# Keys by a scratch in memory and a block turn on VectorE, with the stages around it dealt out over VectorE's light steps

## The chip, the cores and the metric

The kernel runs on one core of one Trainium2 chip. The time is the device time of one execution in microseconds; the profile is one execution taken by the hardware profiler. The engines are called as in the profile: PE (TensorE), PEld (its weight loads), DVE (VectorE), ACT (ScalarE), POOL (GpSimd), SP (SyncE, which here issues DMAs).

## What is computed

The reference is one layer on x of 16 sequences x 256 steps x 512 channels: a recurrent attention over the steps (WKV, with the normed x as keys and `ctx_2048` as values), then a mixture of experts beside a shared MLP, each added with a gate.

```python
x = x + tanh(g_xattn) * wkv(time_decay, time_first, k=layernorm(x), v=ctx_2048)   # a scan over the 256 steps
h = layernorm(x)
shared = (silu(h @ Wgate) * (h @ Wup)) @ Wdown          # 512 -> 2 x 1408 -> 512, all 4096 tokens
routed = sum over each token's 2 best of 8 experts       # 512 -> 2 x 352 -> 512, capacity 1280 per expert
x = x + tanh(g_ffn) * (routed + shared)
```

## The kernel before

The 4096 tokens are 32 tiles of 128; two tiles (k = 0 and 1, one sequence) are a unit, and there are 16 units. The shared MLP runs unit by unit in 11 steps (`JT`): in step s PE makes one block of 128 hidden channels for the 256 tokens (`up_pair`, 24 matmuls into a ring of three banks `PU`, L1024) and one block of the down product of the unit before (`down_block`, 6 matmuls, L1057). ACT takes silu (L834) and a float16 copy (L850), DVE the product of gate and up (`hidden`, L1311), POOL the low half of a two-part float16 split (`hidden_lo`, L634). The ring `srng` holds three blocks, so PE's block n waits for DVE's product of block n - 3. The units 13 to 15 hold their down products back until after the routed part; units 2 to 11 are a hardware loop of two units a turn. After the last unit (about 770 us) come the routed experts, with PE, DMA and the other engines on other work, which the change doesn't touch.

The attention of later units is threaded into these steps. Channels must lie on the partitions and steps along the free axis for the scan, so keys and values are turned. The table `STAGE_AT` gives, for each stage, a step for the unit's two tiles, counted from the step at which PE starts on that unit's own MLP: `"norm_k": (-19, -13)` means that the first tile's norm stands 19 steps ahead, the second's 13. Taken modulo 11 it is the step of the unit that is running. Each engine has its own instruction order, written out by `unit(u)`, which walks the steps and asks `tiles_at(stage, u, s)` what is due; engines meet only through semaphores.

The stages of one tile c, with their engine: `stats_x` (DVE L1229, L1231: mean and variance of x; POOL `inv_std`, L579 to L583: 1/std), `norm_k` (ACT L798: normed x into the one buffer `kbuf`; waits until the tile before is turned), `turn_k` (PE, four 128x128 transposes into the PSUM bank `PT`, L948, ahead of the step's matmuls; waits for `norm_k` and until `PT` is read by `add_y` of the tile two before), `exp_k` (ACT L804, due with `turn_k`), `factors` (POOL L595, L599), `turn_v` (values into `PR`; on PE for the first two units, `PE_TURNED`, and from then by DVE, L1264), `den` (DVE L1247 to L1257), `num` (DVE L1269, L1271), `divide` (DVE L1276, a reciprocal of 128x512, and L1279), `turn_y` (PE, L948 again, back into `PT`), `add_y` (DVE L1284 and the statistics of the sum), `norm_x2` (ACT L813, L814), `split_x` (DVE L1293), then on SP `turn_and_store` (a transposing DMA into `xT`, L422, and a store of xhl, L424) and the load of x for two units on (L399), `logits` (PE L993), `choose` (DVE L1298 to L1305). Routing of four tiles runs on DVE in steps 5 and 7 of even units and 7 and 9 of odd ones (L1383 to L1425).

DVE turns values in blocks of 32x32 only. So `load_ctx` (L406) reads a tile of values from DRAM in an order that already has the blocks in their places: four DMAs of 64 KB, each in runs of 32 numbers, 128 bytes; DVE then turns within the blocks. SP's instructions stand in order, and a wait holds up all that stands behind it. In the first unit SP also starts a store of zeros into `moe_d` (L471) and loads of the shared weights (L412, L415), and a POOL split of them (L624) stands in the start-up.

Of the kernel before, what the change touches and what calls it, by code (L numbers as in the profile page):

```python
# [9 lines left out]
P = 128  # L10
# [42 lines left out]
SQ = 32  # L53
# [1 line left out]
HTILES = HELD * UT  # L55
SP_N = 3
LOOP = (1, 6)
STAGE_AT = {
    "stats_x": (-21, -16),
    "norm_k": (-19, -13),  # L60
    "turn_k": (-18, -12),
    "factors": (-16, -10),
    "turn_v": (-16, -10),
    "den": (-14, -9),
    "num": (-13, -8),
    "divide": (-12, -7),
# [64 lines left out]
LAST = [Route(GROUPS - 1, 14 * (GROUPS - 1), TILES - GT, UT, 0), Route(GROUPS, 14 * (GROUPS - 1) + 12, TILES - UT, UT, UT)]  # L131


def tiles_at(stage, u, s):
    return [(u.shift(-(o // JT)), k) for k, o in enumerate(STAGE_AT[stage])
            if o % JT == s and u.shift(-(o // JT)).exists()]


def key(u, s):
# [3 lines left out]
def build(nc, x, ctx_in, g_x, g_f, t_decay, t_first, router, w_ug, w_dn, s_ug, s_dn, out):  # L143
    es = ExitStack()
    with es:
# [6 lines left out]
        def sem(name):  # L152
            return es.enter_context(nc.semaphore(name))

        xhl_d = nc.dram_tensor("xhl_d", (NTOK, 2 * D), F16, kind="Internal").ap()
        moe_d = nc.dram_tensor("moe_d", (NTOK + 4 * P, D), F32, kind="Internal").ap()
        slot_d = nc.dram_tensor("slot_d", (TRASH + TOPK * NTOK, 2), F32, kind="Internal").ap()

        acc = sb("acc", [P, TILES * D], F32)
# [151 lines left out]
        exps = sem("exps"); consts = sem("consts"); rhi = sem("rhi"); rlo = sem("rlo")  # L311
        x_in = [[sem(f"x_in{p}{k}") for k in range(UT)] for p in range(2)]; v_in = [sem(f"v_in{r}") for r in range(2)]
        bn_done = [sem(f"bn{n}") for n in range(2)]; inv_done = [sem(f"inv{n}") for n in range(2)]
        k_norm = sem("k_norm"); k_turned = sem("k_turned"); v_turned = sem("v_turned"); v_used = sem("v_used")
        ek_ready = sem("ek_ready"); k2_ready = sem("k2_ready")
        d_used = sem("d_used"); scanned_d = sem("scanned_d"); summed_d = sem("summed_d"); nd_ready = sem("nd_ready")
# [74 lines left out]
        def _(sp):  # L391
# [5 lines left out]
            def load_x(u, k):  # L397
                c = u.tile(k)
                sp.dma_start(acc_tile(c), x_rows[bass.ds(c * P, P), :]).then_inc(x_in[u.par][k], 16)  # L399

            def load_ctx(c, r):
                if isinstance(c, int) and c < UT * PE_TURNED:
                    sp.dma_start(ctxb[r], ctx_rows[bass.ds(c * P, P), :]).then_inc(v_in[r], 16)
                else:
                    for q in range(P // SQ):
                        sp.dma_start(ctxb[r][q * SQ:(q + 1) * SQ, :].rearrange("p (k b j) -> p k b j", k=KT, j=SQ),  # L406
                                     ctx_rows[bass.ds(c * P, P), :].rearrange("(b i) (k q j) -> q i k b j", i=SQ, k=KT, j=SQ)[q]
                                     ).then_inc(v_in[r], 16)

            def load_u(m):  # L410
                for g in range(2):
# [36 lines left out]
            def unit(u, first=0):  # L448
                for s in range(first, JT):
                    if s == 1 and not (u.fixed and not 2 <= u.v < FIRST_HELD + 2):  # L450
                        start_sums(u.shift(-2))
                    for v, k in tiles_at("turn_v", u, s):
                        if v.shift(1).exists():
                            wait_alone(v_turned, v.tile(k) + 1)
                            load_ctx(v.tile(k) + 2, k)
                    for m in W_LOAD_AT.get(key(u, s), ()):
                        load_u(m)
                    for v, k in tiles_at("split_x", u, s):
                        turn_and_store(v, k)
                        if v.shift(2).exists():  # L460
                            if u.fixed and u.v in (1, 2):
                                sp.wait_ge(wd_lo, 5 if u.v == 1 and k == 0 else 6 if u.v == 1 else JT)
                                sp.wait_ge(wu_lo, JT)
                            load_x(v.shift(2), k)
                    if key(u, s) in EARLY_LOAD_AT:
                        load_chunk(0, EARLY_LOAD_AT[key(u, s)])
                    for j in D_LOAD_AT.get(key(u, s), ()):
                        load_d(j)
                    if key(u, s) == (0, 7):
                        sp.wait_ge(pmade, PMADE)  # L470
                        sp.dma_start(moe_d[NTOK - HTILES * P:NTOK + 4 * P, :].rearrange("(p a) (b c) -> p (a b) c", p=P, c=P),  # L471
                                     zeros[:, :].unsqueeze(1).to_broadcast([P, (HTILES + 4) * KT, P])).then_inc(moe_started, 16)
# [290 lines left out]
        def _(act):  # L763
# [91 lines left out]
            def unit(u, first=0, also=None):  # L855
                for s in range(first, JT):
                    for v, k in tiles_at("norm_x2", u, s):
                        norm_x2(v, k)
                    for v, k in tiles_at("norm_k", u, s):
                        norm_k(v.tile(k))  # L860
                    for v, k in tiles_at("turn_k", u, s):
                        exp_k(v.tile(k))
                        if v.fixed and v.v == 0 and k == 0:
                            gate_factors()
                    if u.fixed and u.v >= UNITS - 2:
                        if s == (6 if u.v == UNITS - 2 else 1):
                            exp_diff(LAST[u.par])
                    elif u.par == 1 and s == 8 and not (u.fixed and u.v < 0):
                        exp_diff(group_route(u.half))
                    for m in UP_HI_AT.get(key(u, s), ()):  # L870
                        split_up_hi(m)
                    for m in DN_HI_AT.get(key(u, s), ()):
                        split_down_hi(m)
                    if not (u.fixed and u.v < 0):
                        if s > 0:
                            hidden_hi(u, s - 1, buf_of(u))
                        elif not (u.fixed and u.v == 0):
                            hidden_hi(u.shift(-1), JT - 1, u.shift(-1).par)
                        hidden_silu(u, s)
                        if also is not None:  # L880
                            also(s)
# [63 lines left out]
        def _(pe):  # L945
# [116 lines left out]
            def unit(u, first=0):  # L1062
                for s in range(first, JT):
                    for v, k in tiles_at("turn_k", u, s):
                        turn_k(v, k)

                    def attend():
                        for v, k in tiles_at("turn_v", u, s):
                            if v.fixed and v.v < PE_TURNED:
                                turn_v(v, k)  # L1070
                        for v, k in tiles_at("logits", u, s):
                            logits(v, k)
                        if u.fixed and u.v >= UNITS - 2:
                            if s == (7 if u.v == UNITS - 2 else 1):
                                positions(LAST[u.par], TILES - 1 + u.par)
                            if u.v == UNITS - 1 and s == 3:
                                count_all()
                            if u.v == UNITS - 1 and s == 5:
                                place_homes()
                        elif u.par == 1 and s == 8 and not (u.fixed and u.v < 0):  # L1080
                            positions(group_route(u.half), UT * u.v + 3)

                    def attend_late():
                        for v, k in tiles_at("turn_y", u, s):
                            turn_y(v, k)

                    if u.fixed and u.v < 0:
                        attend()
                        attend_late()
                    else:  # L1090
                        if u.fixed and u.v == UNITS - 1 and s == TABLE_AT:
                            turn_table()
                        up_pair(u, s, attend, attend_late)
                    if s > 0 and not (u.fixed and not 1 <= u.v <= FIRST_HELD):
                        down_block(u.shift(-1), s - 1)
                        if s == JT - 1:
                            down_block(u.shift(-1), s)
# [98 lines left out]
        def _(dve):  # L1196
            def wait_alone(s, v):


                dve.wait_ge(s, v)  # L1200
                dve.sem_inc(dve_waits, 1)
# [58 lines left out]
            def turn_v(u, k):  # L1260
# [2 lines left out]
                dve.wait_ge(v_in[k], 64 * (u.v + 1) - 48 * PE_TURNED)  # L1263
                dve.transpose(PR[:, :], ctxb[k]).then_inc(v_turned, 1)  # L1264

            def num(u, k):
                c = u.tile(k)
                v = PR[:, :].rearrange("p (k t) -> p k t", k=KT)
# [163 lines left out]
            def unit(u, first=0, also=None):  # L1432
                for s in range(first, JT):
# [17 lines left out]
                        stats_x(v, k)  # L1451
                    for v, k in tiles_at("split_x", u, s):
                        split_x(v, k)
                    for v, k in tiles_at("divide", u, s):
                        divide(v.tile(k))
                    for v, k in tiles_at("den", u, s):
# [5 lines left out]
                        if v.fixed and v.v == 0 and k == 0:  # L1462
                            gate_table()
                    for v, k in tiles_at("turn_v", u, s):
                        if not (v.fixed and v.v < PE_TURNED):
                            turn_v(v, k)
                    for v, k in tiles_at("choose", u, s):
                        if k == 0:
# [117 lines left out]
```

## Time and profile before

| | before |
|---|---|
| median of 3 runs | 1230.48 us (1228.72 to 1231.92) |
| profiled execution | 1232.66 us, its span 1230.9 us |
| PE busy | 1163.2 us, 94% of the span |
| DVE busy | 682.7 us, 55% |
| POOL busy | 653.7 us, 53% |
| ACT busy | 509.6 us, 41% |
| DMA queue of SP (q1) | 34.3% of 16 engines' span |

Busy shares are over the whole span; the first 770 us are the units with the attention threaded in, the rest is the routed part, in which DVE, ACT and POOL have little to do. A matmul's duration in the rows runs from its issue to its end and overlaps the next one's, so the cost of a group on PE is read from its start to the start of what follows.

### The profile page before, as it was taken

The numbers are of one execution on the slowest core, as the hardware profiler recorded it, in microseconds if no ns is written. First come the engines' busy times: TensorE is split into PE (matmuls) and PEld (weight loads), VectorE is DVE, ScalarE is ACT, GpSimd is POOL, SyncE is SP. The second block draws the span as 40 slices with busy tenths as digits, with TensorE's granted clock in tenths as the row PEclk, the third lists the DMA queues.
The fourth block names the chain that finished last, engine by engine and source line by source line (L and its number), as shares of the span: only waits on it lengthen the run. The fifth ranks groups of instructions, "written<-read, shape, count | busy, mean of one in ns | idle before, by whom it ended". The sixth has DMA issues, their size and how long they took to land. (4 is left out here: it accounts for less than half of the span.)

```text
span 1230.9 us, 25978 instructions
## 1 busy us (share of the span) xinstructions
PE 1163.2 (94%) x8396; PEld 817.2 (66%) x8396; DVE 682.7 (55%) x1357; ACT 509.6 (41%) x915; POOL 653.7 (53%) x754
## 2 busy tenths in 40 slices
PE   1478999999999999999999989999999999999998
PEld 1366777777777777777776767566666666666653
DVE  6776787786786777776777866222222223222112
ACT  5665444443544443544534443333333333333220
POOL 7887457367457457456557542344444444444320
PEclk9998999999999999999999989999999999999999
DMA  8373232232222222222332323999899989997738
GB/s 234 92 206 72 53 70 53 53 69 52 54 66 52 60 61 55 68 49 60 87 69 48 59 65 62 204 178 180 173 169 172 176 171 165 178 169 130 127 50 319
DMA packets 232773, 136.29 MB, mean 111 GB/s; under 512 B 176477, under 2 KB 201077, under 8 KB 232544
## 3 DMA queue, kind: packets, MB, share of 16 engines
q1 hardware_dynamic: 213792, 97.55, 34.3%
q0 software_dynamic: 18048, 37.47, 17.6%
q8 instruction: 51, 0.84, 0.3%
q14 instruction: 50, 0.41, 0.1%
q10 hardware_dynamic: 832, 0.02, 0.0%
HBM read 69.83 MB, written 44.97 MB: 93 GB/s over the span
## 5 line engine op out<-in xcount | busy, mean ns | idle before, releaser
L1024 PE MATMUL PU<-xT,wreg 128*128 128x256 f16 x4224 | 504.5, 276 | 0.4 <-DVE srng L1311 0.4
L1024 PEld LDWEIGHTS PU<-xT,wreg 128*128 128x128 f16 x4224 | 415.1, 99 | 74.8 <-DVE srng L1311 0.7
L753 POOL DMA_INDIRECT moe_d<-wkv,acc x71 | 112.0, 1578 | 217.2 <-ACT wkv L928 214.2
L1131 PE MATMUL PU<-acc,wkv 128*128 x1284 | 214.5, 312 | 0.0
L1057 PE MATMUL PD<-wreg,hreg 128*128 128x512 f16 x858 | 206.4, 379 | 0.0
L634 POOL TENSOR_TENSOR hreg<-srng,hreg 128x256 f16<-128x256 f32 x165 | 134.6, 822 | 73.9 <-ACT hreg L850 72.9
L1131 PEld LDWEIGHTS PU<-acc,wkv 128*128 128x128 f16 x1284 | 125.1, 97 | 69.4
L1545 DVE TENSOR_TENSOR wkv<-PR,wkv 128x384 f16<-128x384 f32 x71 | 39.6, 557 | 208.1 <-ACT wkv L922 148.7
L1152 PE MATMUL PD<-acc,wkv 128*128 (+1 forms) x639 | 149.6, 379 | 1.5 <-DVE wkv L1545 1.5
L834 ACT ACTIVATE srng<-PU 128x256 f32<-128x256 f32 x176 | 66.7, 379 | 201.4 <-PE PU L1024 149.5
L1057 PEld LDWEIGHTS PD<-wreg,hreg 128*128 128x128 f16 x858 | 84.0, 98 | 73.5
L850 ACT ACTIVATE hreg<-srng 128x256 f16<-128x256 f32 x176 | 72.5, 412 | 118.5 <-DVE srng L1311 117.1
L1311 DVE SCALAR_TENSOR_TENSOR srng<-PU,srng 128x256 f32<-128x256 f32 x176 | 72.5, 412 | 85.2 <-ACT srng L834 72.2
L1152 PEld LDWEIGHTS PD<-acc,wkv 128*128 128x128 f16 (+1 forms) x639 | 62.5, 98 | 67.7 <-issue 1.7
L1276 DVE RECIPROCAL wkv<-wkv 128x512 f32<-128x512 f32 x32 | 106.9, 3340 | 0.3
L928 ACT ACTIVATE wkv<-PD,acc 128x512 f32<-128x512 f32 x71 | 48.8, 687 | 106.6 <-PE PD L1152 81.4
L618 POOL DMA_INDIRECT slot_d<-stw,sidx x64 | 68.4, 1068 | 23.0 <-issue 15.8
L918 ACT ACTIVATE wkv<-PU 128x352 f32<-128x352 f32 x71 | 32.9, 463 | 113.4 <-PE PU L1131 47.2
L948 PE MATMUL PT<-ident,wkv 128*128 128x128 f32 x256 | 42.5, 292 | 38.9 <-ACT wkv L798 27.8
L606 POOL TENSOR_TENSOR wkv<-wkv 128x512 f32<-128x512 f32 x32 | 44.4, 1387 | 58.8 <-DVE wkv L1257 58.8
L1131 PE MATMUL PL<-acc,wkv 128*128 x420 | 68.4, 313 | 0.0
L948 PEld LDWEIGHTS PT<-ident,wkv 128*128 128x128 f32 x256 | 32.1, 149 | 48.4 <-ACT wkv L798 30.1
(177 smaller groups left out, 1327.5 us busy)
## 6 DMA issues: line engine op xcount, KB each, us to landing
wreg<-in_L_ffn_w_up_gate SPq DMA_DIRECT2D x48, 176.0 KB
acc<-in_x SPq DMA_DIRECT2D x32, 256.0 KB, 3.0
xhl_d<-wkv SPq DMA_DIRECT2D x32, 256.0 KB, 2.3
wkv<-in_ctx SPq DMA_DIRECT2D x112, 64.0 KB, 2.4
moe_d<-acc SPq DMA_DIRECT2D x13, 512.0 KB
out<-moe_d SPq DMA_DIRECT2D x2, 3328.0 KB, 21.1
acc<-n_L_ffn_shared_w_up_gate SPq DMA_DIRECT2D x16, 256.0 KB, 5.7
wreg<-in_L_ffn_w_down SPq DMA_DIRECT2D x12, 256.0 KB
```

What stands on the lines that cost most here:

```text
L618: pool.indirect_dma_start(out=slot_d, out_offset=bass.IndirectOffsetOnAxis(ap=sidx[:, 2 * (r.at + t) + k:2 * (r.at + t) + k + 1], axis=0), ...
L634: pool.tensor_tensor(hh[:, u.par, m, 1, :], srng[:, r, :], hh[:, u.par, m, 0, :], ALU.subtract).then_inc(hlo_ready, 1)
L753: pool.indirect_dma_start(out=moe_d, out_offset=bass.IndirectOffsetOnAxis(ap=didx[:, t:t + 1], axis=0), in_=ostage[t % 3], in_offset=None, ...
L834: act.activation(srng[:, r, :], PU[r][:, 0:UN], ACT.Silu, scale=1.0 / WS).then_inc(silu_done, 1)
L850: act.activation(hh[:, buf, m, 0, :], srng[:, r, :], ACT.Copy).then_inc(hhi_ready, 1)
L948: mm = pe.transpose(dst[:, kt * P:(kt + 1) * P], src[:, kt * P:(kt + 1) * P], ident[:, :])
L1024: mm = pe.matmul(PU[r][:, gu * UN:(gu + 1) * UN], sU[:, m, gu, a, kt, :], xT[:, u.par, b, kt, :], start=(kt == 0 and a + b == 0), stop=(kt ...
L1057: mm = pe.matmul(PD[t][:, :], hh[:, u.par, j, a, t * P:(t + 1) * P], sD[:, j, b, :], start=(j == 0 and a + b == 0), stop=(j == JT - 1 and ...
L1131: mm = pe.matmul(up_set[t % 2][gu][:, 0:I], xgT[:, t % 4, a, kt, :], weights(h, ((gu * 2 + b) * KT + kt) * I, P, I), start=(kt == 0 and a ...
L1152: mm = pe.matmul(PD[t % 2][:, :], ehT[0:M, t % 2, a, m * P:(m + 1) * P], weights(h, UW + (m * 2 + b) * D, M, D), start=(m == 0 and a + b = ...
L1276: dve.reciprocal(nd[:, 1], nd[:, 1]).then_inc(rcp_done, 1)
L1311: dve.scalar_tensor_tensor(out=srng[:, r, :], in0=PU[r][:, UN:2 * UN], scalar=HS / WS, in1=srng[:, r, :], op0=ALU.mult, op1=ALU.mult).then ...
```

## The change

For units 2 to 15 (tiles 4 to 31) the keys are turned in the way that the values are. ACT's norm writes `kbuf` as before; SP stores `kbuf` to a scratch in DRAM, `k_d` (256 KB, one buffer); once that has landed, SP loads it back into `kbuf` in the block order, with four DMAs; DVE turns it into `PT` by blocks. PE's four transposes for these tiles go. Units 0 and 1 keep PE's turn and the old table, now `FIRST_AT`; the other units use a new `STAGE_AT`. `exp_k` and `load_v` (the load of values, which stood with `turn_v`) have entries of their own. In one step DVE's `turn_k` stands after `hidden`, `add_y`, `stats_x` and `split_x`, and ahead of `divide`, `den`, `num`, `turn_v`.

Steps of the two tiles, modulo 11, where they differ:

| stage | before | after |
|---|---|---|
| stats_x, 1/std | 1, 6 | 6, 0 |
| norm_k | 3, 9 | 9, 3 |
| store_k (SP) | - | 10, 4 |
| load_k (SP) | - | 0, 5 |
| turn_k | 4, 10 (PE) | 2, 7 (DVE) |
| exp_k | 4, 10 | 4, 8 |
| turn_v | 6, 1 | 5, 0 |

```diff
-STAGE_AT = {
+FIRST_AT = {
     "stats_x": (-21, -16),
     "norm_k": (-19, -13),
     "turn_k": (-18, -12),
+    "exp_k": (-18, -12),
     "factors": (-16, -10),
     "turn_v": (-16, -10),
+    "load_v": (-16, -10),
...
+    "store_k": (), "load_k": (),
+}
+STAGE_AT = {
+    "stats_x": (-27, -22),
+    "norm_k": (-24, -19),
+    "store_k": (-23, -18),
+    "load_k": (-22, -17),
+    "turn_k": (-20, -15),
+    "exp_k": (-18, -14),
+    "turn_v": (-17, -11),
+    "load_v": (-16, -10),
+    "factors": (-16, -10),
     "den": (-14, -9),
...
+def turned_by_pe(u):
+
+    return u.fixed and u.v < PE_TURNED
...
+        k_d = nc.dram_tensor("k_d", (P, D), F32, kind="Internal").ap()
...
+            def load_blocks(buf, rows, landed):
+
+                for q in range(P // SQ):
+                    sp.dma_start(buf[q * SQ:(q + 1) * SQ, :].rearrange("p (k b j) -> p k b j", k=KT, j=SQ),
+                                 rows.rearrange("(b i) (k q j) -> q i k b j", i=SQ, k=KT, j=SQ)[q]).then_inc(landed, 16)
+
+            def store_k(c):
+                wait_alone(k_norm, c + 1)
+                sp.dma_start(k_d, kbuf).then_inc(k_out, 16)
+
+            def load_k(c):
+                wait_alone(k_out, 16 * (c + 1 - UT * PE_TURNED))
+                load_blocks(kbuf, k_d, k_in)
...
-                    for v, k in tiles_at("turn_v", u, s):
+                    for v, k in tiles_at("store_k", u, s):
+                        store_k(v.tile(k))
+                    for v, k in tiles_at("load_k", u, s):
+                        load_k(v.tile(k))
+                    for v, k in tiles_at("load_v", u, s):
...
                     for v, k in tiles_at("turn_k", u, s):
-                        turn_k(v, k)
+                        if turned_by_pe(v):
+                            turn_k(v, k)
...
+            def turn_k(c):
+                wait_alone(k_in, 64 * (c + 1 - UT * PE_TURNED))
+                dve.wait_ge(x2_done, c - 1)
+                dve.transpose(PT[:, :], kbuf).then_inc(k_turned, 1)
...
                         split_x(v, k)
+                    for v, k in tiles_at("turn_k", u, s):
+                        if not turned_by_pe(v):
+                            turn_k(v.tile(k))
                     for v, k in tiles_at("divide", u, s):
```

## Rows read from the trace of the kernel before

**Rows 1.** The page's busy tenths in 40 equal slices: PE.

```profile
PE   1478999999999999999999989999999999999998
```

**Rows 2.** Busy us (instructions) by stage: PE, PEld, DVE, ACT, POOL; granted clock, DMA share, GB/s.

```profile
97.00:200.00 103.00, 103.00 (x818) 78.88 (x817) 72.42 (x142) 48.05 (x86) 64.37 (x84) 0.98 0.23 52
...
400.00:500.00 100.00, 100.00 (x806) 76.43 (x804) 73.99 (x148) 46.48 (x81) 57.01 (x76) 1.00 0.27 63
...
770.00:1231.00 461.00, 456.09 (x2742) 272.19 (x2740) 117.78 (x221) 144.11 (x279) 183.91 (x138) 1.00 0.88 171
```

**Rows 3.** PE in order of time, one loop unit: start us, us, instructions xcount.

```profile
386.48 0.60 PE L948 MATMUL PT<-ident,wkv 128*128 128x128 f32 x4
386.91 2.78 PE L1024 MATMUL PU<-xT,wreg 128*128 128x256 f16 x24
...
411.09 0.60 PE L948 MATMUL PT<-ident,wkv 128*128 128x128 f32 x4
411.53 1.15 PE L1024 MATMUL PU<-xT,wreg 128*128 128x256 f16 x9
...
431.74 0.60 PE L948 MATMUL PT<-ident,wkv 128*128 128x128 f32 x4
```

**Rows 4.** PE's waits from 110 to 690 us: total us, times, longest.

```profile
PE PT L948 <- DVE wkv L1279: 0.8, 1, 0.8
PE PT L948 <- ACT wkv L798: 0.4, 1, 0.4
```

**Rows 5.** The chain that ended last, 560 to 775 us: start us, us, what.

```profile
689.08 3.35 DVE wkv L1276
```

**Rows 6.** DVE in order of time, one loop unit [idle before it <- releaser].

```profile
388.32 0.39 DVE L1311 SCALAR_TENSOR_TENSOR srng<-PU,srng 128x256 f32<-128x256 f32 x1
...
392.62 0.42 DVE L1311 SCALAR_TENSOR_TENSOR srng<-PU,srng 128x256 f32<-128x256 f32 x1
...
420.69 0.42 DVE L1311 SCALAR_TENSOR_TENSOR srng<-PU,srng 128x256 f32<-128x256 f32 x1 [1.67 <-ACT srng L834]
...
424.73 0.69 DVE L1229 BATCH_NORM_STATS2 bn<-acc 128x6 f32 x1 [0.36 <-issue]
...
425.71 0.73 DVE L1264 STREAM_TRANSPOSE PR<-wkv 128x512 f32<-128x512 f32 x1
426.35 0.40 DVE L1311 SCALAR_TENSOR_TENSOR srng<-PU,srng 128x256 f32<-128x256 f32 x1
```

**Rows 7.** DMA issues by line: KB each, median us from issue to landing.

```profile
acc<-in_x SPq DMA_DIRECT2D x32, 256.0 KB, 3.0
xhl_d<-wkv SPq DMA_DIRECT2D x32, 256.0 KB, 2.3
wkv<-in_ctx SPq DMA_DIRECT2D x112, 64.0 KB, 2.4
...
xT<-wkv SPq DMA_TRANSPOSE x32, 3.2
```

**Rows 8.** SP's issues in order of time, loop: four context loads.

```profile
399.29 2.99 SPq L406 DMA_DIRECT2D wkv<-in_ctx  x4
```

**Rows 9.** Groups by line, the norm of the keys: busy us, mean ns, idle before.

```profile
L798 ACT ACTIVATE wkv<-acc,nmr,rstd 128x512 f32 (+1 forms) x32 | 26.0, 811 | 5.4 <-POOL nmr L583 4.7
```

**Rows 10.** PE in order of time, first unit [idle before it <- releaser].

```profile
66.39 0.66 PE L948 MATMUL PT<-ident,wkv 128*128 128x128 f32 x4 [1.31 <-ACT wkv L798]
...
95.82 0.38 PE L993 MATMUL PL<-rt_w,xT 128*128 128x16 f16 x8 [6.52 <-DMA xT<-wkv]
```

**Rows 11.** SP's issues in order of time, first unit.

```profile
83.05 0.64 SPq L471 DMA_DIRECT2D moe_d<-hreg  x1
...
86.89 5.81 SPq L422 DMA_TRANSPOSE xT<-wkv  x1
```

**Rows 12.** POOL in order of time, first unit: one 1/std, first and last instruction.

```profile
80.99 0.22 POOL L579 TENSOR_SCALAR ve<-mv 128x1 f32<-128x1 f32 x1
...
82.07 0.26 POOL L583 TENSOR_SCALAR nmr<-mv,rstd 128x1 f32<-128x1 f32 x1 [0.21 <-POOL rstd L581]
```

More of the change, by code:

```diff
@@ L61 @@
     "turn_k": (-18, -12),
+    "exp_k": (-18, -12),
     "factors": (-16, -10),
     "turn_v": (-16, -10),
+    "load_v": (-16, -10),
+    "den": (-14, -9),
+    "num": (-13, -8),
+    "divide": (-12, -7),
+    "turn_y": (-11, -6),
+    "add_y": (-10, -5),
+    "norm_x2": (-9, -4),
+    "split_x": (-8, -3),
+    "logits": (-6, -1),
+    "choose": (-6, 1),
+    "store_k": (), "load_k": (),
[10 more added lines that the diff above has]
+    "factors": (-16, -10),
     "den": (-14, -9),
@@ L131 @@
 LAST = [Route(GROUPS - 1, 14 * (GROUPS - 1), TILES - GT, UT, 0), Route(GROUPS, 14 * (GROUPS - 1) + 12, TILES - UT, UT, UT)]
+def turned_by_pe(u):
+    return u.fixed and u.v < PE_TURNED
 def tiles_at(stage, u, s):
-    return [(u.shift(-(o // JT)), k) for k, o in enumerate(STAGE_AT[stage])
-            if o % JT == s and u.shift(-(o // JT)).exists()]
+    found = []
+    for table, first in ((FIRST_AT, True), (STAGE_AT, False)):
+        for k, o in enumerate(table[stage]):
+            v = u.shift(-(o // JT))
+            if o % JT == s and v.exists() and turned_by_pe(v) == first:
+                found.append((v, k))
+    return found
 def key(u, s):
@@ L313, in build @@
         bn_done = [sem(f"bn{n}") for n in range(2)]; inv_done = [sem(f"inv{n}") for n in range(2)]
+        k_out = sem("k_out"); k_in = sem("k_in");
         k_norm = sem("k_norm"); k_turned = sem("k_turned"); v_turned = sem("v_turned"); v_used = sem("v_used")
@@ L404, in load_ctx @@
                 else:
[L405 to L408, printed above, removed]
+                    load_blocks(ctxb[r], ctx_rows[bass.ds(c * P, P), :], v_in[r])
             def load_u(m):
@@ L860, in unit @@
                         norm_k(v.tile(k))
-                    for v, k in tiles_at("turn_k", u, s):
+                    for v, k in tiles_at("exp_k", u, s):
                         exp_k(v.tile(k))
@@ L1064, in unit @@
                     for v, k in tiles_at("turn_k", u, s):
-                        turn_k(v, k)
+                        if turned_by_pe(v):
+                            turn_k(v, k)
                     def attend():
                         for v, k in tiles_at("turn_v", u, s):
-                            if v.fixed and v.v < PE_TURNED:
+                            if turned_by_pe(v):
                                 turn_v(v, k)
@@ L1464, in unit @@
                     for v, k in tiles_at("turn_v", u, s):
-                        if not (v.fixed and v.v < PE_TURNED):
+                        if not turned_by_pe(v):
                             turn_v(v, k)
```

## The prediction, made before the change was run

> **What bounds the kernel now.** I read the page's busy tenths first: PE stands at 9 from the fourth slice to the end, with two 8s [rows 1]. The table by stage says the same: 103.00 us of 103 from 97 to 200 us and 100.00 of 100 from 400 to 500 at a granted clock of 1.00, against 73.99 us of VectorE there, and 456.09 of 461 in the expert stage [rows 2]. So in the stages that the change touches, TensorE's own instructions are the time, and work taken off PE shortens the span one for one as long as nothing else takes over. Next the order of PE in one unit: the four transposes of normed x (the keys) stand at 386.48 and the matmuls after them start at 386.91; the pair at 411.09 and 411.53 is the unit's other tile; 431.74 is the same place one unit on [rows 3]. A unit is thus 431.74 - 386.48 = 45.26 us, a step 45.26 / 11 = 4.11 us. Last, PE's waits from 110 to 690 us: 0.8 us for VectorE and 0.4 us for ScalarE's norm, so nothing feeds PE late in the loop [rows 4].
>
> **What PE loses.** Tiles 0 to 3 stay on PE. For tiles 4 to 31 four transposes each go, 28 groups. A group costs 386.91 - 386.48 = 0.43 us and 411.53 - 411.09 = 0.44 us [rows 3], 0.87 us a unit. Units 1 to 13 run with PE full and hold 26 of the groups (two a unit). The last of them, in unit 13, stands where VectorE already ends the chain (689.08 us, a reciprocal [rows 5]), so I count 25 x 0.435 = 10.9 us. PE's 0.4 us wait for the norm [rows 4] goes with them: 11.3 us. The two groups of unit 0 lie in the start-up, below.
>
> **What VectorE gains.** One 32x32 block transpose a tile. Its price is in the trace, since the values are turned in this way already: 425.71 to the next instruction at 426.35, 0.64 us [rows 6]; 28 of them make 18 us on an engine busy 74% [rows 2], 1.3 us a unit. That costs nothing if no step of VectorE grows longer than PE's. PE now needs 45.26 - 0.87 = 44.4 us a unit, 4.0 us a step. VectorE's longest step before is step 1: from 420.69 to 426.35, 5.66 us, with the statistics of x from 424.73 and the turn of v from 425.71 at its end [rows 6]. Both leave it, which takes 426.35 - 424.73 = 1.6 us and more off it. They go to step 0 (the other tile's statistics and turn), where only the down-add stands. The key turns go to steps 2 and 7, the first tile's v turn from step 6 to 5. The longest steps left are 4 and 10, with the reciprocal: 388.32 to 392.62, 4.30 us [rows 6], followed by shorter ones. PE waits for VectorE's product only through a ring of three buffers, so 0.3 us beyond a step is caught up in the next. I take nothing for it. What it costs without that cover: 26 x 0.64 = 16.6 us, were VectorE the bound.
>
> **What SP and the DMA engines gain.** Each of the 28 tiles adds a store of 256 KB, a wait for its landing, and four loads of 64 KB in runs of 128 bytes. Nearest rows: a 256 KB store of xhl lands in 2.3 us, and a context load of 64 KB in the same pattern in 2.4 us [rows 7]; four of those take SP 2.99 us to issue [rows 8]. With the norm of 0.81 us [rows 9] the round trip is 0.8 + 2.3 + 3.0 + 2.4 = 8.5 us. From the norm's step to the turn's there are four (9 to 2 over the unit's end for the first tile, 3 to 7 for the second), 4 x 4.0 = 16 us, so 7 us remain. The second tile's trip is the tighter, since its store queues on SP behind the transposing load of an earlier tile's normed x, its xhl store and the next x load: by the landing of the transposing load, 3.2 us [rows 7], I put that at 3 to 4 us, which leaves about 3 us. Behind SP's two new waits are queued the context load (needed a unit later), the transposed x (needed two steps later by the logits) and the next x. That x now has three steps, 12 us, to land before its statistics, and lands in 3.0 us [rows 7]. Cover enough; I take zero. Below zero there is nothing to gain, as PE waits for no load in the loop; above it stands what the third rival gives.
>
> A rule that speaks against the change: the four context loads with their 128-byte runs take 2.99 + 2.4 = 5.4 us here, the transposing load 3.2 us [rows 7, 8]. The Trainium skill, page "VectorE: DVE Perf Modes", section "The three transpose paths", warns that a plain DMA copy that transposes by strides is 19 times slower than the transposing DMA where the innermost stride is large; by it the load would be an estimated 61 us, fifteen steps. The trace disagrees for runs of this length: 1.7 times, by the sum just made.
>
> **ScalarE and GpSimd.** The norm and the exponential move, none is added. The first tile's exponential stays one step ahead of the PE turn of y that waits for it, the second's goes from one step to three. GpSimd's 1/std moves with the statistics: nothing in the loop.
>
> **The start-up.** Unit 0, where PE's rows at 66.39 and 95.82 lie, is a chain of all engines. PE waits 1.31 us for the norm of tile 4 at 66.39, but then 6.52 us at 95.82 for the transposed x of tile 3 [rows 10]; that wait swallows what PE saves before it. What sets it is SP: the store of zeros at 83.05, then the transposing load at 86.89 behind them [rows 11]. Now two key round trips stand ahead of the zeros, and one more 1/std on GpSimd in step 0 of unit 0, ahead of that of tile 2's second norm. One takes 80.99 to 82.33, 1.34 us [rows 12]. Bounds: -1.3 us (PE's wait at 66.39 turns out to be on the path) to +4 us (the zeros go out later by a whole store of 2.3 us plus part of a load). I take +1.3 us, the row of 1/std, as the engine that has no idle time there.
>
> **The tail.** Unit 14 is set by VectorE's chain [rows 5]; its work is the same, one turn comes a step earlier. 0, bounds -1 to +1.
>
> **Sum.** -11.3 + 1.3 + 0 = -10.0 us. The profiled execution of 1232.66 us becomes 1222.7; against the median of 1230.48, 2.2 us lower, 1220.5 us. The forecast's own range adds the bounds: -1.3 - 1.3 - 1 and +2.7 + 1, that is 1217 to 1224.
>
> **Rivals.**
> (1) The start-up gains. If tile 3's transposed x lands earlier, since the turn of v that SP waits for ahead of the zeros stands a step earlier, the 6.52 us wait shrinks by up to a step: 4 us more, 1216, down to 1212. Against: SP has two more transfers there.
> (2) The light steps aren't light. If one of the two key turns of a unit meets a late VectorE (routing adds to steps 5 and 7 of the units in turn), PE waits in its ring: 13 x 0.64 = 8.3 us given back, 1229 us, no change that can be told from the spread (0.3%, 3.7 us, is what a measurement of this kernel can tell). For it: 4.30 us steps beside 4.0 us of PE. Against: VectorE had a 5.66 us step before and PE still waited only 0.8 us [rows 4, 6].
> (3) Slower: the round trip through memory becomes the wait. VectorE is in order; it stands at the key turn in step 7 until the four loads have landed, and the product that PE's ring needs is behind it. It decides from a trip longer than the 16 us plus the ring's two steps; then each tile pays what is over, and from 0.4 us a tile the sign turns. 1 us on 26 tiles makes 26 - 10 = +16 us, 1246 us. Against: 8.5 us by the rows, 12 with SP's queue. Chance 0.08. The same mechanism with a load far past the trip's cover has 0.01 of its own, since the same pattern has its row. With the load of 61 us that the Trainium skill's factor of 19 gives ("VectorE: DVE Perf Modes", "The three transpose paths"), 26 tiles would pay some 45 us each, about 2,400 us in all.
> (4) The PE turns go, but the start-up grows by more than its bound, since the key's transfers delay the zeros and with them unit 1: 4 to 8 us given back, 1224 to 1228.
>
> **How the numbers follow.** Forecast 0.68, rival 1 0.08, rival 2 0.10, rival 3 with the rule's 0.09, rival 4 0.05. Predicted 1220.5. A range of 1215 to 1229 takes in the forecast, rivals 2 and 4 and part of rival 1, leaving out under 2 in 10. Faster by over 0.3% (below 1226.8): 0.68 + 0.08 + some of rivals 2 and 4, 0.81. Within: 0.10, most of rival 2. Slower: 0.09.
>
> **What the profile after would show.** Right: 16 transposes of keys on PE instead of 128, a unit of 44.4 us, no PE wait on VectorE's product in the loop, 28 more block transposes on VectorE at 0.73 us with no idle time before them. Wrong: idle time of VectorE before the key turn (rival 3); PE's matmuls waiting for VectorE's product (rival 2); unit 1 starting more than 4 us later than now (rival 4), or earlier (rival 1).

## The result, and the profile after

The changed kernel takes 1226.2 us (median of 8 runs, 1224.83 to 1231.09) against 1231.3 us for the kernel before on the same chip (8 runs): ratio 0.9965 [0.995, 0.9981]. That is 4 to 5 us faster where 10 were forecast. A second set on another chip gave 1227.84 us and 0.9963 [0.9949, 0.9976]. The profiled execution shown here is the slowest of its eight (1231.09 us, span 1229.3 us); the profile of the second set (1228.30 us, span 1226.6 us) stands beside it in the table, so that what only one execution shows can be told.

I follow three places on PE: the logits of tile 3 (unit 1 can start), of tile 27 and of tile 31.

| start of the logits on PE, us | before | after | second set |
|---|---|---|---|
| tile 3 | 95.82 | 101.42 | 101.18 |
| tile 27 | 638.68 | 638.67 | 636.79 |
| tile 31 | 728.87 | 727.62 | 724.89 |
| end of the span | 1230.9 | 1229.3 | 1226.6 |

The start-up loses 5.6 and 5.4 us. From tile 3 to tile 27, twelve units, 5.6 and 7.2 us are won where 12 x 0.87 = 10.4 were counted. From tile 27 to 31 another 1.2 and 2.1 us are won where 0.44 + 0.4 = 0.8 were counted (the 25th group of transposes and PE's 0.4 us wait for the norm, which both lie at 658.50 us of the kernel before); after that 0.3 us, where none was counted.

The page's PE tenths and the windows by stage of the changed kernel, with the columns of [rows 1, 2]:

```profile
PE   1487999999999999999999989999999999999998
```

```profile
97.00:200.00 103.00, 98.58 (x780) 74.92 (x781) 75.91 (x143) 44.18 (x81) 60.33 (x79) 0.95 0.42 92
400.00:500.00 100.00, 99.51 (x792) 74.72 (x790) 78.01 (x158) 45.26 (x82) 54.55 (x80) 1.00 0.36 82
770.00:1231.00 461.00, 454.48 (x2735) 271.55 (x2733) 117.56 (x220) 144.33 (x279) 184.23 (x138) 1.00 0.88 170
```

PE was busy for all of the first two windows before, and is not now: in the first 4.42 us are missing (all of it the start-up, which now ends at 101.42 us), in the second 0.49 us. VectorE rose from 73.99 to 78.01 us, and the share of the DMA engines from 0.27 to 0.36.

PE in order of time where nothing disturbs it, one unit from the turn of y of its first tile in that step to the next unit's, and PE's waits from 110 to 690 us (answers to [rows 3, 4]):

```profile
421.50 0.60 PE L998 MATMUL PT<-ident,wkv 128*128 128x128 f32 x4
421.94 3.44 PE L1074 MATMUL PU<-xT,wreg 128*128 128x256 f16 x30
...
440.42 0.60 PE L998 MATMUL PT<-ident,wkv 128*128 128x128 f32 x4
...
465.85 0.60 PE L998 MATMUL PT<-ident,wkv 128*128 128x128 f32 x4
```

```profile
PE PT L998 <- DVE wkv L1335: 2.3, 3, 1.5
PE PU L1074 <- issue: 1.7, 3, 0.6
PE PD L1107 <- issue: 0.3, 1, 0.3
```

The unit is 465.85 - 421.50 = 44.35 us, the two turns of y are the only turns left in it. But PE's waits went from 1.6 us, all of it at 658 us and later and so behind the hardware loop, to 4.3 us, of which 2.8 lie in the loop: the turn of y waits for VectorE's division, and 2.0 us are waits for nothing that the profile shows ("issue"). These last stand in step 1 of units 3, 5, 9 and 11, so in four of five turns of the hardware loop, always in the odd unit; in the fifth turn, and in one of the four, the turn of y waits in step 5.

VectorE's key turn, all 28 (duration in ns, least, median, most; below it, idle time of VectorE just before it):

```profile
L1320 DVE STREAM_TRANSPOSE PT<-wkv x28: 710/717/727, 63.1 to 671.8; 128x512 f32<-128x512 f32 x28
...
  DMA wkv<-k_d: 2.6, 1
```

Only one turn of 28 found its keys missing, at 86.03 us in the start-up.

The start-up of the changed kernel on SP and PE in order of time (answers to [rows 10, 11]):

```profile
74.85 0.36 SPq L444 DMA_DIRECT2D k_d<-wkv  x1
...
80.98 2.98 SPq L439 DMA_DIRECT2D wkv<-k_d  x4
84.00 1.57 SPq L461 DMA_DIRECT2D hreg<-in_L_ffn_shared_w_down  x3
85.69 3.15 SPq L439 DMA_DIRECT2D wkv<-in_ctx  x4
88.88 0.64 SPq L521 DMA_DIRECT2D moe_d<-hreg  x1
89.63 8.85 SPq L468 DMA_TRANSPOSE xT<-wkv  x1
...
73.59 0.38 PE L1043 MATMUL PL<-rt_w,xT 128*128 128x16 f16 x8 [2.45 <-DMA xT<-wkv]
...
101.42 0.38 PE L1043 MATMUL PL<-rt_w,xT 128*128 128x16 f16 x8 [10.23 <-DMA xT<-wkv]
101.65 6.59 PE L1074 MATMUL PU<-xT,wreg 128*128 128x256 f16 x33
```

SP issues the second key's store at 74.85 and can load it back only at 80.98. Behind that stand the last weights, the context and the zeros, at 88.88 (83.05 before). The transposing load of tile 3 then shares the queue with the zeros and takes 8.85 us, 5.81 before. PE waits 10.23 us where it waited 6.52.

What happens once a loop turn, on GpSimd, ScalarE and PE of the changed kernel in order of time:

```profile
288.58 0.96 POOL L668 DMA_INDIRECT slot_d<-stw,sidx  x1 [0.30 <-issue]
289.55 0.69 POOL L684 TENSOR_TENSOR hreg<-srng,hreg 128x256 f16<-128x256 f32 x1
290.33 0.23 POOL L629 TENSOR_SCALAR ve<-mv 128x1 f32<-128x1 f32 x1
...
291.65 0.67 POOL L684 TENSOR_TENSOR hreg<-srng,hreg 128x256 f16<-128x256 f32 x1
...
290.84 0.38 ACT L884 ACTIVATE srng<-PU 128x256 f32<-128x256 f32 x1 [7.24 <-remote]
...
292.42 0.38 ACT L884 ACTIVATE srng<-PU 128x256 f32<-128x256 f32 x1 [0.22 <-POOL hreg L684]
...
290.70 0.60 PE L1074 MATMUL PU<-xT,wreg 128*128 128x256 f16 x4 [0.52 <-issue]
```

The same place in the kernel before, GpSimd:

```profile
284.61 0.96 POOL L618 DMA_INDIRECT slot_d<-stw,sidx  x1 [0.30 <-issue]
285.59 1.30 POOL L634 TENSOR_TENSOR hreg<-srng,hreg 128x256 f16<-128x256 f32 x2
...
289.80 0.23 POOL L579 TENSOR_SCALAR ve<-mv 128x1 f32<-128x1 f32 x1 [0.92 <-DVE mv L1231]
```

In step 10 of an even unit GpSimd sends the slots of a group's last two tiles, two indirect DMAs for each, 1.27 us apart. Behind them stand the low halves of blocks 9 and 10, which free the buffers in which ScalarE's silu of the odd unit's blocks 0 and 1 writes (the profile calls the first of these waits "remote"; by the code it is for block 9's low half). Before, both low halves ran at once (x2 in 1.30 us); now the 1/std of x, moved from step 1 to step 0 with its statistics, stands between them.

### The profile page after: what moved, and what is told of

It is laid out like the page before. It is cut to its first block, busy times and chain, and to the rows that moved or that the text cites. A ratio compares the mean times of both kernels' runs of the same rounds, so it can differ in the third digit from the quotient of the medians.

```text
span 1229.3 us, 26044 instructions
## 1 busy us (share of the span) xinstructions
PE 1153.9 (94%) x8284; PEld 805.0 (65%) x8284; DVE 705.1 (57%) x1385; ACT 489.3 (40%) x901; POOL 632.7 (51%) x754
## 4 chain that ended last, share of the span: by engine, by line
PE 82%; DVE 6%; issue 3%; DMA 2%; ACT 1%; POOL 1%; SPq 1%; DVEq 0%; POOLq 0%; ACTq 0%
PE PU L1074 30%; PE PU L1182 16%; PE PD L1107 13%; PE PD L1203 11%; PE PL L1182 5%; PE PR L1193 2%; DMA xT<-wkv 1%; PE PR L1217 1%; PE PT L1217 1%; PE PD L1217 1%; DVE wkv L1332 1%; PE PT L998 1%; DVE wkv L1349 1%; DVE srng L1367 1%; DMA k_d<-wkv 0%
## 5 line engine op out<-in xcount | busy, mean ns | idle before, releaser
L684 POOL TENSOR_TENSOR hreg<-srng,hreg 128x256 f16<-128x256 f32 x165 | 119.4, 728 | 43.2 <-ACT hreg L900 42.3
L656 POOL TENSOR_TENSOR wkv<-wkv 128x512 f32<-128x512 f32 x32 | 38.7, 1209 | 75.1 <-DVE wkv L1308 75.0
L629 POOL TENSOR_SCALAR ve<-mv 128x1 f32<-128x1 f32 x64 | 14.3, 224 | 107.7 <-DVE mv L1282 104.4
L998 PE MATMUL PT<-ident,wkv 128*128 128x128 f32 x144 | 26.5, 315 | 37.1 <-ACT wkv L848 26.2
```

The source lines that it names most:

```text
L684: pool.tensor_tensor(hh[:, u.par, m, 1, :], srng[:, r, :], hh[:, u.par, m, 0, :], ALU.subtract).then_inc(hlo_ready, 1)
```

## The experiments

Four questions: is the start-up's loss the zeros behind the key's trip; do the transfers cost PE in the loop; is it GpSimd's queue in the odd units; and what part has the moved 1/std. In the table a pass is one turn of the hardware loop (two units), the mean of the five between the logits of tiles 7 and 27; the forecast for it is 90.48 - 4 x 0.435 = 88.74 us. Ratios are against the kernel before on the same chip.

| run | median us | ratio, 95% | tile 3 on PE, us | pass, us |
|---|---|---|---|---|
| before | 1231.16 | | 95.82 | 90.48 |
| after_again | 1227.84 | 0.9963 [0.9949, 0.9976] | 101.18 | 89.61 |
| zeros_after | 1221.00 | 0.9906 [0.9888, 0.9924] | 91.81 | 89.70 |
| zeros_before | 1226.37 | 0.9957 [0.9943, 0.9971] | 90.10 | 90.50 |
| no_trip | 1222.95 | 0.9928 [0.9913, 0.9943] | 97.20 | 89.14 |
| traffic_before | 1232.27 | 1.0008 [0.9997, 1.0018] | 95.21 | 90.52 |
| sends_after | 1223.91 | 0.9942 [0.9928, 0.9956] | 100.92 | 88.73 |
| sends_before | 1230.21 | 0.9993 [0.9984, 1.0002] | 94.89 | 90.48 |
| both_after | 1214.92 | 0.9875 [0.986, 0.989] | 92.13 | 88.73 |
| lo_first | 1226.78 | 0.9956 [0.9943, 0.997] | 100.43 | 89.32 |
| lo_first_zeros | 1220.66 | 0.9911 [0.9896, 0.9926] | 91.54 | 89.31 |
| stats_late | 1231.52 | 0.9993 [0.9984, 1.0002] | 97.75 | 89.96 |
| stats_late_both | 1217.56 | 0.9883 [0.9862, 0.9903] | 90.69 | 88.73 |

**The changed kernel again** (after_again), unchanged, beside the first experiments.

> The changed kernel once more, for a second profile. Theory: it loses about 5.6 us in the start-up (PE's logits of tile 3 at 101.4 us against 95.8 before) and wins 0.24 us a tile from there to tile 27 instead of 0.43; both should come back within 1.5 us: tile 3 at 100 to 103 us, tile 27 at 637 to 641 us, a median of 1225 to 1228 us. Rival: the profiled execution was an unlucky one; then tile 3 lands at 96 to 98 us, and the loss lies in the loop.

1227.84 us, with tile 3 at 101.18 us and a pass of 89.61 us: the start-up's loss repeats, and so does a pass 0.87 us longer than forecast.

**The zeros moved from unit 0 to unit 1**, in the changed kernel and in the kernel before:

```diff
-                    if key(u, s) == (0, 7):
+                    if key(u, s) == (1, 8):
```

> The changed kernel with SP's store of zeros moved from step 7 of unit 0 to step 8 of unit 1, behind tile 3's transposing load. Theory (SP's queue): the zeros stand ahead of that load, so it lands about 3.2 us after its issue at 88 to 89 us, PE's logits of tile 3 come at 91 to 93 us instead of 101.4, and the time is 7 to 9 us under the changed kernel, 1217 to 1219 us. Rival (GpSimd's 1/std of unit 2 is what holds unit 0 up): the load is issued late anyway, tile 3 stays within 2 us of 101, and the time stays at 1225 to 1227 us.

> The kernel before with the same move of the zeros. Theory (SP's queue): tile 3's logits come at 90 to 91 us instead of 95.8, the time falls by 4 to 6 us to 1225 to 1227 us, so that the distance between the two kernels grows from 4 or 5 us to about 8. Rival: the zeros are not what the load waits for, and the time stays within 1.5 us of 1231.

SP and PE of the changed kernel with the zeros moved:

```profile
85.29 2.89 SPq L439 DMA_DIRECT2D wkv<-in_ctx  x4
88.30 1.29 SPq L468 DMA_TRANSPOSE xT<-wkv  x1
...
91.81 0.35 PE L1043 MATMUL PL<-rt_w,xT 128*128 128x16 f16 x8
```

The transposing load takes 1.29 us in place of 8.85, and tile 3's logits come 9.4 us earlier than in after_again, with no wait. The kernel before gains too, but less (95.82 to 90.10). The difference between the two kernels at tile 3 falls from 5.4 to 1.7 us. So most of the start-up's loss at tile 3 is the key's trip ahead of the zeros and the zeros ahead of tile 3's transposed x. Not all of it reaches the end: 6.8 us behind tile 3 PE now waits 2.48 us for the division, and the time, 1221.0 us, stays above the 1217 to 1219 us expected. The change is worth 0.9906 / 0.9957 = 0.9949 in place of 0.9963, which the intervals of the two ratios don't tell apart.

The pass stays at 89.70 us: the loop's loss is another one. PE's waits in the window of [rows 4], of which the two for the division lie behind the loop:

```profile
PE PU L1074 <- issue: 3.6, 6, 0.9
PE PT L998 <- DVE wkv L1335: 1.7, 2, 0.9
```

Here each of the five turns has a stall in step 1 and none waits for the division, and yet the passes, 89.60 to 89.80 us, are as long as in after_again (89.57 to 89.66 us), where some turns have the one, some the other.

**No round trip**: VectorE turns what the norm left in the buffer. The kernel leaves out the block order, so the keys are turned within their blocks only.

```diff
-                    for v, k in tiles_at("store_k", u, s):
-                        store_k(v.tile(k))
-                    for v, k in tiles_at("load_k", u, s):
-                        load_k(v.tile(k))
...
-                wait_alone(k_in, 64 * (c + 1 - UT * PE_TURNED))
+                wait_alone(k_norm, c + 1)
```

> The changed kernel without the store and the loads of the keys: VectorE turns what the norm left in the buffer, so the keys are turned within blocks only; SP's waits and 512 KB of traffic a tile go, every VectorE instruction stays. If the traffic causes the loop's loss (PE's stalls that no wait explains), the loop wins the full 10.4 us from tile 3 to tile 27, no such stalls are left, and with an earlier start-up the time is 1217 to 1220 us. If VectorE, behind GpSimd's slot sends, causes it, PE still waits 0.5 to 0.8 us for the divide in every odd unit, the loop wins only 5 to 7 us, and the time is 1221 to 1224 us.

Tile 3 comes at 97.20 us, so of 5.4 us of loss 4.0 go with the trips and 1.4 stay. The time, 1222.95 us, is the one expected if GpSimd's sends are the cause; the stalls do what was expected of the traffic. The pass falls from 89.61 to 89.14 us; none of PE's waits is called "issue" any more, those for the division stay (0.7 us of them in the loop, in three of its five turns), in the window of [rows 4]:

```profile
PE PT L994 <- DVE wkv L1331: 2.6, 5, 1.2
```

I read the missing stalls as traffic that holds PE up. The next kernel was made for that, and spoke against it.

**The traffic alone, in the kernel before**: PE keeps the key turns; for 20 tiles a buffer that nobody reads is stored in the step after each norm and loaded back in block order in the same step or the next.

```diff
+    "store_k": (-18, -12),
+    "load_k": (-17, -12),
...
+            def store_k(c):
+                wait_alone(k_in, 64 * (c + 1 - UT * TRIPS_FROM))
+                wait_alone(k_norm, c + 1)
+                sp.dma_start(k_d, dump).then_inc(k_out, 16)
```

> The kernel before, keys turned on PE as they were, with the key's round trip added for ten units of the hardware loop (units 4 to 13, 20 tiles) on a buffer that nobody reads: 256 KB stored, four block-order loads of 64 KB, issued by SP after the norm as in the changed kernel. No compute instruction is added or moved. Theory: the transfers themselves cost PE, which shows stalls of 0.3 to 0.7 us a loop pass that no semaphore explains; over the 20 tiles 1.5 to 3 us, 1232.5 to 1234.5 us. Rival: transfers that nobody waits for cost nothing, and the changed kernel's loss in the loop lies in its waits or in its own instructions: 1231 us within 0.1%, no such stalls.

1.0008 [0.9997, 1.0018], a pass of 90.52 against 90.48 us, no such stall:

```profile
400.00:500.00 100.00, 100.00 (x805) 76.42 (x804) 74.11 (x147) 46.27 (x81) 57.08 (x75) 1.00 0.37 87
```

The DMA share is 0.37 as in the changed kernel, and PE is busy for all of the window. The added transfers alone cost PE nothing here. What this run doesn't have is the context load at its new place: SP issues it at 292.62 us, 9.7 us behind the odd unit's first turn of y, where the changed kernel has it 1.2 us behind that turn (287.65 us), next to the stall.

**One tile's slots sent later**, in both kernels: those of the group's fourth tile in step 4 of the odd unit in place of step 10 of the even one. Each tile's send is two indirect DMAs, so step 10 keeps two of its four DMAs (the expectations call the move one slot send of four, as a group has four tiles).

```diff
-                        for t in ((0,), (1,), (2, 3))[s - 8]:
-                            send_slots(group_route(u.half - 1), t)
+                        send_slots(group_route(u.half - 1), s - 8)
+                    if u.par == 1 and s == 4 and not (u.fixed and (u.v < 3 or u.v == UNITS - 1)):
+                        send_slots(group_route(u.half - 1), 3)
```

> The changed kernel with the last of four slot sends of GpSimd moved from step 10 of even units to step 4 of the next. Theory: in odd units VectorE starts step 1 some 4 us late, because ScalarE's silu waits for a ring buffer that GpSimd frees behind four sends of 1.27 us; the reciprocal and the division then end 0.2 to 0.6 us too late for PE's turn of y. With three sends left in the step PE's waits for the division in the loop (0.18, 0.39 and 0.36 us in the repeated run) shrink to under 0.1 each, the PE stalls without a shown wait stay at 0.3 to 0.7 us a loop pass, and the whole gains 0.5 to 2 us: 1225.5 to 1227.5 us. Rival: the sends have nothing to do with it (the memory traffic slows VectorE's or PE's own instructions): waits and time stay, 1227.5 to 1228.5 us.

> The kernel before with the same move of one slot send. Theory: the kernel before has the same late start of step 1 in odd units, but its division has a step's slack ahead of PE's turn of y, so nothing is gained: 1230.5 to 1231.5 us, within 0.1% of before. Rival: the sends cost PE in the kernel before too: 1229 us or less.

The ratio falls from 0.9963 to 0.9942, some 2.6 us, a little more than I expected, and the pass is 88.73 us, the forecast's 88.74. Both kinds of stall are gone from the loop, the "issue" ones too, which I had expected to stay, although all the traffic is still there. What is left of PE's waits in the window of [rows 4] is one, at 685 us behind the loop:

```profile
PE PT L999 <- DVE wkv L1336: 1.1, 1, 1.1
```

The kernel before gains nothing that can be told (0.9993, pass 90.48): with 1.74 us more of PE's own work a pass it isn't waiting for GpSimd. So in the changed kernel what stands behind GpSimd's sends sets the pass. Where PE waits for the division, the chain is in the profile: from the sends over the low halves, silu and VectorE's product to the division and PE's turn of y it is longer than PE's own work. In the turns with a stall alone the loss is tied to the sends too, since it goes with them, but the last link to PE is not in the profile.

**Both moves together** in the changed kernel.

> The changed kernel with both moves, the store of zeros into unit 1 and one slot send into step 4. Theory: the two losses are apart and add: 1221.0 us (zeros moved) less 0.5 to 2 us, 1219 to 1220.5 us, tile 3's logits on PE at about 92 us and tile 27's at 629 to 631 us. Rival: the loop's loss is all the traffic's, so 1221 us and tile 27 at 631 us as with the zeros alone.

1214.92 us, 0.9875 [0.986, 0.989], below what was expected and faster than either kernel. Against the kernel before with the zeros moved the ratio is 0.9875 / 0.9957 = 0.9918, 10.1 us, by the two intervals give or take some 2.5 us. The kernel before with both moves was not run; if the moved send is worth to it what it was alone (0.9993, no clear gain), an estimated 9 us are left. Tile 27 minus tile 3 is 9.9 us shorter than in zeros_before, where 10.4 were counted.

**The low half ahead of the fourth tile's send**: both sends stay in step 10, only the order on GpSimd changes, to tell the lateness of the low half from the sends themselves.

```diff
+                        send_slots(group_route(u.half - 1), s - 8)
+                        if s == 10:
+                            hidden_lo(u, 9)
+                            send_slots(group_route(u.half - 1), 3)
```

> The changed kernel with all four slot sends left in step 10 of even units, but GpSimd's low half of block 9 put between the third and the fourth send, where it was behind the fourth. Theory A: what costs is that this low half is late, since it frees the buffer for ScalarE's silu of block 0 of the odd unit; then the result is that of the moved send: no PE stall of 0.3 to 0.9 us in step 1 of odd units, no wait for the division in the loop, a loop pass of 88.7 us in place of 89.6, 1223.5 to 1224.5 us. Theory B: what costs is the fourth send itself, its descriptors beside the other transfers at that time; then the stalls stay, a pass is 89.4 us or more, and the time 1227 to 1228.5 us.

> The same with the store of zeros moved into unit 1. Theory A: as with both moves before, tile 3's logits at 92 us, loop passes of 88.7 us, 1214.5 to 1216 us. Theory B: 1220.5 to 1221.5 us, as with the zeros alone.

Neither theory came out whole. The "issue" stalls are gone, as A has it, but the pass is 89.32 us and the time 1226.78 us, nearly B's. PE's waits in the window of [rows 4]:

```profile
PE PT L1003 <- DVE wkv L1340: 3.2, 6, 0.9
PE PL L1048 <- DMA xT<-wkv: 0.4, 1, 0.4
```

And one pass in order of time on GpSimd, ScalarE, VectorE, PE:

```profile
285.39 0.69 POOL L687 TENSOR_TENSOR hreg<-srng,hreg 128x256 f16<-128x256 f32 x1
286.25 0.98 POOL L668 DMA_INDIRECT slot_d<-stw,sidx  x1 [0.17 <-issue]
...
289.89 0.67 POOL L687 TENSOR_TENSOR hreg<-srng,hreg 128x256 f16<-128x256 f32 x1
...
294.91 0.81 ACT L868 ACTIVATE wkv<-acc,nmr,rstd 128x512 f32 x1 [3.88 <-POOL nmr L633]
...
296.64 0.36 ACT L889 ACTIVATE srng<-PU 128x256 f32<-128x256 f32 x1
...
297.03 0.42 DVE L1372 SCALAR_TENSOR_TENSOR srng<-PU,srng 128x256 f32<-128x256 f32 x1 [2.39 <-ACT srng L889]
...
303.53 0.69 DVE L1340 TENSOR_TENSOR wkv<-wkv 128x512 f32<-128x512 f32 x1
...
304.35 0.65 PE L1003 MATMUL PT<-ident,wkv 128*128 128x128 f32 x4 [0.37 <-DVE wkv L1340]
```

Block 9's low half is in time now (285.39), but block 10's, behind the last sends and the 1/std, comes at 289.89. The lateness went on down GpSimd's queue: the 1/std of the attention's sum is late behind it, ScalarE's norm stands 3.88 us for that, the silu of block 2 stands behind the norm, VectorE stands 2.39 us for this silu, and its division ends just too late for PE. It is the time that GpSimd's queue takes in these steps that costs, not the place of one low half.

**The statistics of x a step later** for a unit's second tile, as before the change; alone and with both moves.

```diff
-    "stats_x": (-27, -22),
+    "stats_x": (-27, -21),
```

> The changed kernel with the statistics of x of a unit's second tile, and so their 1/std on GpSimd, one step later: step 1 in place of 0, where they stood in the kernel before. Theory: GpSimd's queue behind the four slot sends is what PE waits for in odd units; its 1/std of 1.4 us then stands behind the low half of block 10 that frees silu's buffer, so a loop pass falls from 89.6 to 89.0 to 89.4 us; and in unit 0 the 1/std no longer stands ahead of that of tile 2, so tile 3's logits come 1 to 1.5 us earlier, at 99.8 to 100.3 us; 1224 to 1226 us. Rival: the place of the 1/std doesn't matter, since the sum of GpSimd's work in these steps is the same and a 1/std of the other statistics waits there too: 1227 to 1228.5 us, passes of 89.6 us.

> The same with the store of zeros in unit 1 and one slot send moved to step 4 of odd units. Theory: with the send moved nothing waits for GpSimd in the loop, so there only the start-up can gain, 0 to 1.5 us: tile 3's logits at 90.5 to 92 us, passes of 88.7 us, 1213.5 to 1215 us. Rival: as without it, 1214.9 us within 0.3 us, or more where the later statistics make the norm late.

In the start-up it does what was expected and more: tile 2's logits come at 70.43 us as in the kernel before (73.53 in after_again), tile 3's at 97.75 us, 3.4 us earlier. In the loop it does the reverse, 89.96 us a pass, and the whole is 1231.52 us. The larger part of that loss lies behind the loop: tile 27 to tile 31 takes 93.34 us, 88.10 in after_again. VectorE and PE show why the passes grow:

```profile
291.54 0.69 DVE L1280 BATCH_NORM_STATS2 bn<-acc 128x6 f32 x1 [0.27 <-issue]
...
302.07 0.69 DVE L1335 TENSOR_TENSOR wkv<-wkv 128x512 f32<-128x512 f32 x1
```

```profile
PE PT L998 <- DVE wkv L1335: 5.6, 6, 2.1
PE PL L1043 <- DMA xT<-wkv: 2.0, 2, 1.5
PE PD L1107 <- issue: 0.6, 2, 0.4
```

The statistics now stand in step 1 on VectorE, which is already late there, ahead of the key turn and the division; PE's waits for the division rise to 5.6 us, some 3.5 of them in the loop, the rest, the longest, behind it. There PE also waits 1.5 us for a transposed x. So step 0 is the better place in the loop and the worse one in unit 0. With the send moved the loop keeps its 88.73 us and tile 3 comes at 90.69 us, yet the whole is 1217.56 us, 0.9883 [0.9862, 0.9903], no better than both moves alone: behind the loop PE waits 2.6 us for the division and 1.3 us for VectorE's product.

## Why the prediction was wrong

**What PE loses** was right (in [rows 1] PE stands at 9 from the fifth slice on, not the fourth, which changes nothing). A unit that nothing holds up takes 44.35 us, 44.4 was said, and a pass of 88.73 us in the kernels with the send moved is the forecast's 88.74.

**What VectorE gains**: the price was right (0.72 us by the record, 0.62 to 0.63 to the next start), and 27 of 28 turns had their keys. "I take nothing for it" was not. The argument was about the lengths of VectorE's own steps; what made it late was standing 4 us for silu in odd units, which the kernel before also shows (the wait before its product ends at 467.72 there, 4.48 us) and which PE's longer unit still covered.

**SP and the DMA engines** in the loop, zero: right as far as PE's and VectorE's waits go, since no key turn and, in the two profiles of the changed kernel, no logits of the loop waited for a load. The added transfers alone cost nothing that can be told (1.0008). Taking the trips out of the changed kernel shortened its late pass by 0.47 us; with the send moved they cost nothing (88.73 us). The rival by the factor of 19 of the Trainium skill, page "VectorE: DVE Perf Modes", section "The three transpose paths", didn't come for these runs of 128 bytes: the four block-order loads are issued in 2.98 us, and only the one turn at 86.03 us waited.

**ScalarE and GpSimd, "nothing in the loop"**: this is the second step that failed. The 1/std moved into step 0 falls behind the sends and ahead of the low half of block 10. A pass came out 0.87 us longer than forecast (89.61 against 88.74): over the five passes of the table 4.3 us of 8.7 are missing. Of this the queue's share is shown by moving a send: all of it went. That the 1/std is the part of the queue that matters is not shown: moving it back lengthened the pass, for VectorE's sake.

**The start-up**, +1.3 with +4 as the bound, is the first step that failed: it was 5.4 to 5.6 us. The mechanism was named in rival 4 and given a chance of 0.05: the key's transfers delay the zeros, these delay tile 3's transposed x. The working put a price on one store and part of a load (2.3 us and some), but SP waits for the key's store to land behind the weight loads, 80.98 - 74.85 = 6.1 us, and then the zeros move with the transposing load and stretch it from 5.81 to 8.85 us. The 1/std was mis-sized too: with the statistics that move with it, it delays tile 2 by 3.1 us and is worth 3.4 us at tile 3, not 1.3. The two overlap (4.0 us go without the trips, 3.4 without the 1/std, 5.4 in all).

**The tail**, 0 with bounds of 1: from tile 27 to the end 1.6 and 2.4 us are won, of which 0.8 were counted in unit 13. So 0.8 and 1.6 us were won there that weren't forecast; no run was made to tell why.

**The sum**: with the second set's profile +5.36 in the start-up, -7.25 to tile 27, -2.09 to tile 31, -0.32 after it, -4.3 us in all for the forecast's -10.0. The forecast's terms in the same places are +1.3, -10.4, -0.8 and 0. So the start-up costs 4.1 us more than the sum has it and the loop gives 3.2 us less, and 1.6 us behind the loop make up for a part by luck. Where both hindrances are cleared, the change is worth some 9 to 10 us. That this meets the forecast is in part luck as well: between zeros_before and both_after the start-up still loses 2.0 us, and tile 27 to 31 gains 3.2.

**The rivals**: 4 is what happened in the start-up. Its time (1224 to 1228) holds the result, but by luck: it had no loss in the loop, nor the gain behind it. 2 had PE waiting for a late VectorE, but at the key turn and through the ring; what waited was the turn of y, and the cause was GpSimd. 1 and 3 didn't come.

**What stays open** is how PE is held in the stalls called "issue". They are there in the changed kernel with late low halves, and gone without the trips, with the sends moved, or with block 9's low half put forward. They end some 0.5 us after that low half does, but no instruction of PE there waits for it by the code, and traffic and late low halves without the new order (traffic_before) show none. The runs without stalls lack the late low half, the trips, or the context load at its new place; but stats_late has all three and stalls in one of its five turns only. So no condition for them is shown. The stalls cost as much as the division's waits: in zeros_after they are all that PE waits for in the loop, and the pass is 0.96 us over the forecast's.

## What to carry to other kernels

Work taken off the bounding engine is worth its price only as long as the next longest chain is shorter, and that chain may run through engines that are little more than half busy: look for the place in a loop turn where a helper engine's queue bunches up, and ask what stands behind it before moving anything into it. A steady-state argument says nothing of the start-up: walk each in-order queue there again, with every new wait and all that stands behind it, and ask what a large transfer that is issued later will collide with.

## What was not expected of the hardware

A transposing load of 256 KB that is issued right behind a large store takes 5.8 to 8.9 us to issue and 1.3 us without it. And PE can stand for 0.2 to 0.9 us, in the middle of a group of matmuls too (20 of the pair's 24 had run at 290.70 us of the changed kernel), without a wait that the profile can name.
